# Products with C and drives with B over both channel halves in one VectorE instruction, GpSimd on the last state group, and another step list

## The chip, the cores and the metric

The kernel runs on one core of a Trainium2 chip. The metric is the device time of one execution in microseconds. The kernel before took 2538.3 us as the median of three runs (2537.08 to 2540.64).

## The reference

The network takes 64 images and, for each, 128 text vectors. It cuts an image into 8x8 patches, projects them to 64 tokens of 128 channels, adds a class token and a position factor, and appends the text: 193 tokens of 128 channels for each image. What follows is a Mamba block, a layer norm, self-attention with 8 heads, a layer norm, a feed-forward layer with GELU, a layer norm, and a mixture of 16 experts of which each image takes one. The part that the change touches is the scan over the tokens with 256 inner channels and 16 states:

```python
def step(h, t):
    dt_t, B_t, C_t, u_t = t
    h = jnp.exp(dt_t[:, :, None] * A) * h + (dt_t * u_t)[:, :, None] * B_t[:, None, :]
    return (h, jnp.einsum('bdn,bn->bd', h, C_t))
```

For each channel and state there are a decay (`exp(dt * A)`), a drive (`dt * u * B`), the recurrence, a product with C, and the sum over the states.

## The kernel before, in words

Everything is float32. The work goes by pairs of images: 32 pairs, 2 x 193 = 386 columns (W) each, the channels on the partitions. The 256 inner channels are two halves of 128 (H2), the 16 states four groups of four (NG = 4, CH = 4). A chunk c (0 to 7) is one half (c % 2) of one state group (c // 2): 4 x 386 = 1544 elements on each partition. The tile hst has four slots for chunks (c % 4), so that slot c is used again by chunk c + 4.

A chunk goes through five steps. ScalarE makes its decays (`C dec c`, L468, four instructions into one of two buffers). The drive (`C drv c`, the product of dtu and the replicated B) is made by VectorE for the chunks in ON_DVE (L59, L953), and by GpSimd in two halves a and b (L341) for the other two, 5 and 7. VectorE scans (`C scan c`, L968) and multiplies with C (`C hc c`, L980). TensorE adds the four states into PSUM with eight matmuls against the identity (`C sum c`, L578, tile yp), which counts y_mm up and gives the slot free. After all eight sums, `C g` (L986) multiplies yp with the gate z, and `C out` projects.

B and C of a state group are replicated over the partitions by two transfers on SyncE's queue (`F bc 0` to `C bc 3`, L311) into one of two buffers of bc_rep (group % 2). A load waits until the products with C of the group two before it have been made (hc_done).

GpSimd has four drive parts in each pair, the first half of attention's output scaling (`A o0`, L348), the sum into outb (`E out`, L354), and the load of the chosen expert (`E wsel`). Each drive part waits for dtu, for B, for its slot (y_mm) and for a counter called window. VectorE counts that up with a 1x1 memset (L1002) right ahead of each of the four maxima of attention (`A max00`, `A max01`, `A max10`, `A max11`, L1003), which read PSUM. The k-th drive part of a pair needs the k-th of the maxima of the pair before.

The order of the work is written out in ORDER (L76): each entry names a step and how many rounds its pair lags behind. Every engine walks through the same list and issues its own steps in this order, and semaphores tie the engines together. Each engine is in order, so a step that waits holds all that stands behind it on its engine. The names of other steps that are spoken of below:

- VectorE: `K pos` (tokens), `F x0` (first layer norm, three instructions), `F poly0`, `F poly1`, `F dtl`, `F dts`, `F dtu` (softplus and dt*u), `A nrm` and `E2 nrm`, `E3 nrm`, `E4 xm` (ends of the other layer norms), `E hh` (residual), `A qaug0`, `A qaug1` (adds the turned maxima to q), `B o1`, `E msum`, `E top`, `E gate`, `E gbc`, `E gbias` (choice of the expert).
- TensorE: `F in_u`, `F in_z`, `F xp`, `F dt`, `A qk`, `A v`, `A s..` (scores), `A mt.` (transposes of the maxima), `A st..` (scores turned), `A pv.`, `B sel1`, `C out`, `C skip`, `B ao`, `E f1a`, `E f1b`, `E f2` (feed-forward), `E gbm` (broadcast of the gates), `E y2`, `K mm.` (patch projection), and the means and variances of the layer norms.
- ScalarE: the squares, reciprocal roots, exponentials, SiLU and GELU, and copies out of PSUM.

## Time and profile before

| | |
|---|---|
| median of three runs | 2538.3 us (2537.08 to 2540.64) |
| the profiled execution's own time | 2537.42 us |
| its span, first to last instruction | 2535.5 us |
| mean granted TensorE clock | 0.977 of full speed |
| VectorE busy | 2332.0 us, 92% |
| TensorE matmuls busy | 2293.9 us, 90% |
| ScalarE busy | 1625.4 us, 64% |
| GpSimd busy | 493.0 us, 19% |
| transfers | 275.01 MB, 108 GB/s on average |

Busy time counts an instruction from its start to its end; neighbours on one engine can overlap by a little, so the distance between two starts says what an instruction costs in a row of them. A note in brackets behind a row of a timeline gives the idle time ahead of it and what ended it. "x2" is two like instructions shown as one, with their common duration. In the rows PE is TensorE, DVE VectorE, ACT ScalarE, POOL GpSimd, SP SyncE.

### The profile page before, as it was taken

The numbers are of one execution on the slowest core, as the hardware profiler recorded it, in microseconds if no ns is written. First come the engines' busy times: TensorE is split into PE (matmuls) and PEld (weight loads), VectorE is DVE, ScalarE is ACT, GpSimd is POOL, SyncE is SP. The second block draws the span as 40 slices with busy tenths as digits, with TensorE's granted clock in tenths as the row PEclk, the third lists the DMA queues.
The fourth block names the chain that finished last, engine by engine and source line by source line (L and its number), as shares of the span: only waits on it lengthen the run. The fifth ranks groups of instructions, "written<-read, shape, count | busy, mean of one in ns | idle before, by whom it ended". The sixth has DMA issues, their size and how long they took to land. (4 is left out here: it accounts for less than half of the span.)

```text
span 2535.5 us, 35146 instructions
## 1 busy us (share of the span) xinstructions
PE 2293.9 (90%) x13210; PEld 1360.5 (54%) x13210; DVE 2332.0 (92%) x2219; ACT 1625.4 (64%) x2758; POOL 493.0 (19%) x292
## 2 busy tenths in 40 slices
PE   5779999999999999999999999999999999999875
PEld 4345555555555555555555555555555555555442
DVE  2999999999999999999999999999999999999941
ACT  2457666667766666766666776666677666667642
POOL 0221212222121222121122212122221212221210
PEclk8899999999999999999999999999999999999986
DMA  3332333323233332333332323233233333322200
GB/s 116 125 129 101 131 108 118 123 87 132 106 130 109 107 119 102 124 114 120 118 107 103 117 104 133 106 128 114 87 131 106 130 109 107 129 92 108 87 9 11
DMA packets 69116, 275.01 MB, mean 108 GB/s; under 512 B 8539, under 2 KB 30948, under 8 KB 65252
## 3 DMA queue, kind: packets, MB, share of 16 engines
q1 hardware_dynamic: 66900, 268.55, 29.7%
q0 software_dynamic: 2048, 4.23, 0.6%
q8 instruction: 104, 1.70, 0.3%
q14 instruction: 64, 0.52, 0.1%
HBM read 258.52 MB, written 14.23 MB: 108 GB/s over the span
## 5 line engine op out<-in xcount | busy, mean ns | idle before, releaser
L968 DVE TENSOR_TENSOR_SCAN hst<-dec,hst 128x1544 f32<-128x1544 f32 x256 | 859.0, 3366 | 2.4 <-POOL hst L341 2.3
L578 PE MATMUL yp<-hst,ident_s 128*128 128x386 f32 x2048 | 730.8, 499 | 12.3 <-DVE hst L980 12.2
L341 POOL TENSOR_TENSOR hst<-dtu,bc_rep 128x772 f32<-128x772 f32 x128 | 368.1, 2876 | 1880.1 <-DVE mark_s L1002 1781.9
L468 ACT ACTIVATE dec<-dt,a_neg 128x384 f32<-128x384 f32 x1024 | 541.1, 605 | 46.4 <-DVE hst L968 37.0
L578 PEld LDWEIGHTS yp<-hst,ident_s 128*128 128x128 f32 x2048 | 379.1, 191 | 286.6 <-issue 39.7
L980 DVE TENSOR_TENSOR hst<-hst,bc_rep 128x1544 f32<-128x1544 f32 x256 | 456.8, 1785 | 0.1
L953 DVE TENSOR_TENSOR hst<-dtu,bc_rep 128x1544 f32<-128x1544 f32 x192 | 358.1, 1879 | 0.3
L495 ACT ACTIVATE pT<-ap 128x1544 f32<-128x1544 f32 (+1 forms) x128 | 186.3, 1455 | 235.1 <-PE ap L578 235.1
L1003 DVE TENSOR_REDUCE negm<-ap 128x8 f32<-128x1544 f32 (+1 forms) x128 | 225.0, 1758 | 23.9 <-issue 23.9
L578 PE MATMUL fe<-x,tap_s 128*128 128x386 f32 x512 | 177.4, 499 | 6.1 <-DVE x L835 6.1
L578 PE MATMUL fe<-x_t,tokw_s 112*128 112x128 f32 x1344 | 168.5, 283 | 2.0 <-ACT dt L437 1.7
L578 PEld LDWEIGHTS fe<-x_t,tokw_s 112*128 112x128 f32 x1344 | 161.6, 197 | 9.8 <-issue 9.2
L578 PE MATMUL ap<-kT,qT 32*128 32x193 f32 (+1 forms) x2048 | 117.2, 342 | 52.0 <-DVE negm L1003 48.9
L578 PEld LDWEIGHTS ap<-kT,qT 32*128 32x128 f32 (+1 forms) x2048 | 74.1, 158 | 128.9 <-DVE negm L1003 87.4
L578 PEld LDWEIGHTS fe<-x,tap_s 128*128 128x128 f32 x512 | 95.1, 191 | 88.2 <-DVE x L835 25.8
L522 ACT ACTIVATE hid<-fe,colt 128x386 f32<-128x386 f32 x128 | 71.2, 581 | 101.5 <-PE fe L578 100.9
L578 PE MATMUL ap<-qT,kT 32*128 32x193 f32 (+1 forms) x2048 | 118.6, 346 | 12.7 <-ACT pT L495 6.5
L547 ACT ACT_TABLE_LOAD x99 | 127.0, 1283 | 1.8
L578 PE MATMUL fe<-h,w_s 128*128 128x386 f32 x256 | 98.6, 509 | 24.7 <-ACT zs L422 20.6
L578 PE MATMUL ap<-pT,v_s 128*32 128x193 f32 (+1 forms) x2048 | 99.4, 334 | 14.7 <-ACT pT L495 14.6
L527 ACT ACTIVATE lge<-lgm 1x32 f32<-1x32 f32 x32 | 7.3, 228 | 158.7 <-DVE lgm L1060 158.7
L578 PEld LDWEIGHTS ap<-qT,kT 32*128 32x128 f32 (+1 forms) x2048 | 74.9, 160 | 57.5 <-issue 34.4
(148 smaller groups left out, 2961.2 us busy)
## 6 DMA issues: line engine op xcount, KB each, us to landing
bc_rep<-bc_scratch SPq DMA_DIRECT2D x256, 772.0 KB, 5.2
x_t<-in_xh SPq DMA_DIRECT2D x32, 1176.0 KB, 10.1
h_scratch<-h_new SPq DMA_DIRECT2D x32, 193.0 KB, 2.6
h_res<-h_scratch SPq DMA_DIRECT2D x32, 193.0 KB, 5.4
out<-outb SPq DMA_DIRECT2D x32, 193.0 KB, 2.2
wsel<-in_wexp POOLq DMA_DIRECT2D x64, 64.5 KB, 2.1
h_new<-in_txt SPq DMA_DIRECT2D x32, 128.0 KB, 5.4
bc_scratch<-xd SPq DMA_DIRECT2D x32, 48.2 KB, 1.5
```

The lines of the kernel that those rows point to most:

```text
L341: pool.tensor_tensor(hst[:, c % SLOTS, j0:j0 + HALF, :], dtu[:, par, half:half + 1, :].to_broadcast([128, HALF, W]), bc_rep[:, g % 2, 0, j ...
L468: last = A(dec[:, slot, j, :, 1:T], src, ACT.Exp, scale=a_neg[:, k:k + 1])
L495: A(pT[0:n, t, :, :].rearrange("p (g e) q -> p g (e q)", g=4), ap[0:n, :, 0:W], ACT.Exp).then_inc(s["p_done"], 1)
L522: A(hid[:, j, :], fe[:, j % 2, 0:W], ACT.Gelu, bias=col("b1", j)).then_inc(s["gelu_done"], 1)
L527: A(lge[:, :, :], lgm[:, :, :], ACT.Exp).then_inc(s["lge_done"], 1)
L547: act.preload_act_table_set(want)
L578: return pe.matmul(out_ps, lhsT, rhs, start=first, stop=last)
L953: V.tensor_tensor(hst[:, c % SLOTS, :, :], dtu[:, par, half:half + 1, :].to_broadcast([128, NG, W]), bc_rep[:, g % 2, 0, :, :], ALU.mult). ...
L968: V.tensor_tensor_scan(x, dec[:, slot, :, :, :].rearrange("p j b t -> p (j b t)"), x, 0.0, ALU.mult, ALU.add).then_inc(s["scan_done"], 1)
L980: V.tensor_tensor(x, x, bc_rep[:, g % 2, 1, :, :], ALU.mult).then_inc(s["hc_done"], 1)
L1003: V.tensor_reduce(negm[0:n, t, :, :, HD].rearrange("p e g -> p g e"), ap[0:n, :, 0:W].rearrange("p g (e k) -> p g e k", e=GRP), AX.X, ALU. ...
```

## The change

GpSimd drives the two chunks of the last state group (6 and 7) and VectorE chunks 0 to 5. VectorE's drives are grouped by state group in DRIVES: (0, 1), (2, 3) and (4, 5), each one instruction of 2 x 1544 = 3088 elements over two slots of hst, with dtu of both halves and B repeated over the halves. The product with C is likewise made once for each state group, over both slots, after the scans of both chunks (`C hc g` with g from 0 to 3; drives are named by their first chunk). The semaphores drive_done and hc_done count these instructions, and so all that wait for them: the loads of B and C, the state sums, ScalarE's write into dtu. The drive parts on GpSimd are 6a, 6b, 7a and 7b and wait for the four maxima in this order. ORDER is replaced as a whole, with other places for many steps.

```diff
--- before.py
+++ after.py
@@ -56,9 +56,13 @@
 EPS = 1e-5
 SMALL = 1 / 64
 SLOTS = 4
-ON_DVE = (0, 1, 2, 3, 4, 6)
+ON_DVE = (0, 1, 2, 3, 4, 5)
 ON_POOL = tuple(c for c in range(NCH) if c not in ON_DVE)
 HALF = NG // 2
+DRIVES = tuple(d for g in range(CH) for d in (
+    ((H2 * g, H2 * g + 1),) if H2 * g in ON_DVE and H2 * g + 1 in ON_DVE else
+    tuple((c,) for c in (H2 * g, H2 * g + 1) if c in ON_DVE)))
+DRIVE_OF = {c: k for k, d in enumerate(DRIVES) for c in d}
 LN_2, LN_3 = -0.49997422, 0.32797226
 ROOT = LN_3 ** 0.5
 SHIFT = LN_2 / (2 * ROOT)
@@ -74,28 +78,26 @@
 
 
 ORDER = (
-    ("K x", 2), ("C bc 2", 3), ("K txt", 1), ("C bc 3", 3), ("E out", 6), ("E store", 6), ("F bcst", 2),
-    ("F bc 0", 2), ("E hres", 4), ("C drv 7a", 3), ("A o0", 4), ("C drv 7b", 3), ("E wsel", 5), ("F hstore", 1),
-    ("F bc 1", 2), ("F x0", 1), ("E2 sq", 4), ("A nrm", 3), ("E2 rstd", 4), ("C dec 3", 2), ("E2 nrm", 4),
-    ("C hc 1", 2), ("C drv 2", 2), ("A qk", 3), ("C drv 3", 2), ("F u", 1), ("C scan 2", 2), ("F in_z", 1),
-    ("A qk_ev", 3), ("A v", 3), ("F zs", 1), ("A v_ev", 3), ("E f1a", 4), ("C scan 3", 2), ("A s00", 3),
-    ("C sum 1", 2), ("E ga", 4), ("C hc 2", 2), ("E f1b", 4), ("A max00", 3), ("E gb", 4), ("C drv 5a", 2),
-    ("A s01", 3), ("C hc 3", 2), ("C dec 4", 2), ("E f2", 4), ("C drv 4", 2), ("A max01", 3), ("C drv 5b", 2),
-    ("E3 sq", 4), ("C dec 5", 2), ("E3 var", 4), ("C sum 2", 2), ("C scan 4", 2), ("E3 rstd", 4), ("A mt0", 3),
-    ("F xp", 1), ("A qaug0", 3), ("C dec 6", 2), ("E3 nrm", 4), ("C drv 6", 2), ("A st00", 3), ("C sum 3", 2),
-    ("A pr00", 3), ("E hh", 4), ("C scan 5", 2), ("F xd", 1), ("A st01", 3), ("F dt", 1), ("A pr01", 3),
-    ("F sp_v", 1), ("C hc 4", 2), ("A pv0", 3), ("F sp_e", 1), ("C scan 6", 2), ("E4 mean", 4), ("A o_ev0", 3),
-    ("C dec 7", 2), ("A sel0", 3), ("C sum 4", 2), ("E4 sq", 4), ("F poly0", 1), ("C hc 5", 2), ("F sp_q", 1),
-    ("E4 var", 4), ("A rd0", 3), ("A s10", 3), ("F poly1", 1), ("F sp_l", 1), ("C sum 5", 2), ("C hc 6", 2),
-    ("E4 rstd", 4), ("A max10", 3), ("E4 xm", 4), ("A s11", 3), ("E msum", 4), ("A max11", 3), ("E lg", 4),
-    ("C sum 6", 2), ("E top", 4), ("F dtl", 1), ("A mt1", 3), ("E lge", 4), ("E gate", 4), ("A qaug1", 3),
-    ("E gbm", 4), ("A st10", 3), ("C scan 7", 2), ("K mm0", 0), ("A pr10", 3), ("K mm1", 0), ("A st11", 3),
-    ("E gbc", 4), ("F dts", 1), ("A pr11", 3), ("C hc 7", 2), ("E y2", 4), ("K mm2", 0), ("F dtu", 1), ("A pv1", 3),
-    ("E gbias", 4), ("C drv 0", 1), ("C sum 7", 2), ("B o_ev1", 3), ("C dec 0", 1), ("K pos", 0), ("C drv 1", 1),
-    ("B sel1", 3), ("C dec 1", 1), ("C g", 2), ("C out", 2), ("C scan 0", 1), ("E outa", 4), ("B rd1", 3),
-    ("F mean", 0), ("C skip", 1), ("A sq", 2), ("B o1", 3), ("F sq", 0), ("C hc 0", 1), ("C dec 2", 1), ("F var", 0),
-    ("A var", 2), ("B ao", 3), ("C scan 1", 1), ("F rstd", 0), ("C sum 0", 1), ("A rstd", 2), ("E2 var", 3),
-    ("F in_u", 0),
+    ("K x", 1), ("C bc 2", 2), ("K txt", 0), ("E hres", 4), ("C bc 3", 2), ("C scan 4", 2), ("E3 rstd", 4),
+    ("A max01", 3), ("C dec 6", 2), ("E3 nrm", 4), ("A mt0", 3), ("F xd", 1), ("E hh", 4), ("A qaug0", 3),
+    ("C drv 6b", 2), ("F bcst", 1), ("C scan 5", 2), ("A st00", 3), ("F dt", 1), ("A pr00", 3), ("F sp_v", 1),
+    ("A st01", 3), ("C scan 6", 2), ("C sum 3", 2), ("A pr01", 3), ("F sp_e", 1), ("A pv0", 3), ("F poly0", 1),
+    ("C hc 2", 2), ("F sp_q", 1), ("E4 mean", 4), ("A o_ev0", 3), ("E4 sq", 4), ("A sel0", 3), ("E4 var", 4),
+    ("A rd0", 3), ("A s10", 3), ("F poly1", 1), ("F bc 0", 1), ("E store", 5), ("E4 rstd", 4), ("C sum 4", 2),
+    ("A max10", 3), ("A o0", 3), ("F sp_l", 1), ("C drv 7a", 2), ("E4 xm", 4), ("A s11", 3), ("C dec 7", 2),
+    ("E msum", 4), ("F dtl", 1), ("E lg", 4), ("C sum 5", 2), ("A max11", 3), ("C drv 7b", 2), ("E top", 4),
+    ("A mt1", 3), ("F dts", 1), ("E lge", 4), ("E gate", 4), ("E wsel", 4), ("A qaug1", 3), ("E gbm", 4),
+    ("K mm0", 0), ("C scan 7", 2), ("A st10", 3), ("K mm1", 0), ("A pr10", 3), ("E gbc", 4), ("F dtu", 1),
+    ("A st11", 3), ("C hc 3", 2), ("E y2", 4), ("A pr11", 3), ("K mm2", 0), ("A pv1", 3), ("C drv 0", 1),
+    ("C sum 6", 2), ("B o_ev1", 3), ("C dec 0", 1), ("C sum 7", 2), ("C dec 1", 1), ("K pos", 0), ("E gbias", 4),
+    ("C scan 0", 1), ("F hstore", 0), ("F bc 1", 1), ("E outa", 4), ("B sel1", 3), ("F mean", 0), ("B rd1", 3),
+    ("C out", 2), ("C g", 2), ("E out", 4), ("F sq", 0), ("C dec 2", 1), ("B o1", 3), ("C scan 1", 1), ("F var", 0),
+    ("A sq", 2), ("F rstd", 0), ("A var", 2), ("B ao", 3), ("F x0", 0), ("A rstd", 2), ("C skip", 1), ("C drv 2", 1),
+    ("E2 sq", 3), ("E2 var", 3), ("F in_u", 0), ("E2 rstd", 3), ("C dec 3", 1), ("A nrm", 2), ("E2 nrm", 3),
+    ("C hc 0", 1), ("A qk", 2), ("F u", 0), ("F in_z", 0), ("A qk_ev", 2), ("C scan 2", 1), ("A v", 2), ("F zs", 0),
+    ("C sum 0", 1), ("A v_ev", 2), ("C scan 3", 1), ("A s00", 2), ("E f1a", 3), ("C sum 1", 1), ("A max00", 2),
+    ("E ga", 3), ("C hc 1", 1), ("E f1b", 3), ("E gb", 3), ("A s01", 2), ("E f2", 3), ("C drv 4", 1), ("C dec 4", 1),
+    ("E3 sq", 3), ("C dec 5", 1), ("E3 var", 3), ("C sum 2", 1), ("F xp", 0), ("C drv 6a", 1),
 )
 LAG = {"K": -1, "F": 0, "C": 1, "A": 2, "B": 3, "E": 3}
 LAGS = tuple(lag for _, lag in ORDER)
@@ -298,13 +300,13 @@
 
             def bc_store(f, par):
 
-                waits(("xd_evac", 2 * f + 2), ("hc_done", NCH * (f - 1)))
+                waits(("xd_evac", 2 * f + 2), ("hc_done", CH * (f - 1)))
                 sp.dma_start(bc_dram[par], xd[32:64, :]).then_inc(s["bc_out"], 16)
 
             def bc_load(g):
                 def f(m, par):
 
-                    used = NCH * m + H2 * (g - 1)
+                    used = CH * m + g - 1
                     waits(*([("bc_out", 16 * m + 16)] if g == 0 else []), ("hc_done", used))
                     for k in range(2):
                         rows = bc_dram[par, k * NS + NG * g:k * NS + NG * g + NG, :]
@@ -442,7 +444,7 @@
 
             def sp_square(f, par):
                 act.wait_ge(s["lp_step"], 3 * f + 1)
-                need(act, "drive_done", len(ON_DVE) * (f - 1))
+                need(act, "drive_done", len(DRIVES) * (f - 1))
                 need(act, "drv_done", 2 * len(ON_POOL) * (f - 1))
                 A(dtu[:, par, :, :], sp_c[:, :, :], ACT.Square, bias=shift_s[:, :], scale=ROOT).then_inc(s["sq_step"], 1)
 
@@ -666,7 +668,7 @@
                 half, g, slot = c % H2, c // H2, c % SLOTS
 
                 def f(m, _):
-                    pe.wait_ge(s["hc_done"], NCH * m + c + 1)
+                    pe.wait_ge(s["hc_done"], CH * m + g + 1)
                     for j in range(NG):
                         last = mm(yp[:, half, 0:W], ident_s[:, :], hst[:, slot, j, :], False,
                                   g == CH - 1 and j == NG - 1)
@@ -941,17 +943,24 @@
                                 ).then_inc(s["dtu_done"], 1)
 
 
-            def drive(c):
-
-                half, g = c % H2, c // H2
+            def drive(chunks):
+
+                c0, c1, g = chunks[0], chunks[-1], chunks[0] // H2
 
                 def f(m, par):
                     V.wait_ge(s[f"b_in{g % 2}"], 16 * (CH // 2 * m + g // 2 + 1))
-                    if c == ON_DVE[0]:
+                    if c0 == 0:
                         V.wait_ge(s["dtu_done"], m + 1)
-                    need(V, "y_mm", NCH * m + c - SLOTS + 1)
-                    V.tensor_tensor(hst[:, c % SLOTS, :, :], dtu[:, par, half:half + 1, :].to_broadcast([128, NG, W]),
-                                    bc_rep[:, g % 2, 0, :, :], ALU.mult).then_inc(s["drive_done"], 1)
+                    need(V, "y_mm", NCH * m + c1 - SLOTS + 1)
+                    if c0 < c1:
+                        V.tensor_tensor(hst[:, c0 % SLOTS:c1 % SLOTS + 1, :, :],
+                                        dtu[:, par, :, :].unsqueeze(2).to_broadcast([128, H2, NG, W]),
+                                        bc_rep[:, g % 2, 0, :, :].unsqueeze(1).to_broadcast([128, H2, NG, W]), ALU.mult
+                                        ).then_inc(s["drive_done"], 1)
+                    else:
+                        half = c0 % H2
+                        V.tensor_tensor(hst[:, c0 % SLOTS, :, :], dtu[:, par, half:half + 1, :].to_broadcast([128, NG, W]),
+                                        bc_rep[:, g % 2, 0, :, :], ALU.mult).then_inc(s["drive_done"], 1)
                 return f
 
             def scan(c):
@@ -961,7 +970,7 @@
                     n = NCH * m + c
                     V.wait_ge(s["dec_done"], n + 1)
                     if c in ON_DVE:
-                        V.wait_ge(s["drive_done"], len(ON_DVE) * m + ON_DVE.index(c) + 1)
+                        V.wait_ge(s["drive_done"], len(DRIVES) * m + DRIVE_OF[c] + 1)
                     else:
                         V.wait_ge(s["drv_done"], 2 * (len(ON_POOL) * m + ON_POOL.index(c) + 1))
                     x = hst[:, c % SLOTS, :, :].rearrange(flat)
@@ -969,15 +978,15 @@
                                          ALU.add).then_inc(s["scan_done"], 1)
                 return f
 
-            def times_c(c):
-                g = c // H2
+            def times_c(g):
+                c0 = H2 * g
 
                 def f(m, _):
-                    V.wait_ge(s["scan_done"], NCH * m + c + 1)
-                    if c % H2 == 0:
-                        V.wait_ge(s[f"c_in{g % 2}"], 16 * (CH // 2 * m + g // 2 + 1))
-                    x = hst[:, c % SLOTS, :, :]
-                    V.tensor_tensor(x, x, bc_rep[:, g % 2, 1, :, :], ALU.mult).then_inc(s["hc_done"], 1)
+                    V.wait_ge(s["scan_done"], NCH * m + c0 + H2)
+                    V.wait_ge(s[f"c_in{g % 2}"], 16 * (CH // 2 * m + g // 2 + 1))
+                    x = hst[:, c0 % SLOTS:c0 % SLOTS + H2, :, :]
+                    V.tensor_tensor(x, x, bc_rep[:, g % 2, 1, :, :].unsqueeze(1).to_broadcast([128, H2, NG, W]), ALU.mult
+                                    ).then_inc(s["hc_done"], 1)
                 return f
 
             def gated(m, par):
@@ -1091,7 +1100,7 @@
                  "E hh": add_res,
                  "E4 xm": xm_out, "E msum": pool_tokens,
                  "E top": top, "E gate": gate_out, "E gbc": gate_copy, "E gbias": gate_bias}
-                | {f"C drv {c}": drive(c) for c in ON_DVE} | {f"C scan {c}": scan(c) for c in range(NCH)} | {f"C hc {c}": times_c(c) for c in range(NCH)}
+                | {f"C drv {d[0]}": drive(d) for d in DRIVES} | {f"C scan {c}": scan(c) for c in range(NCH)} | {f"C hc {g}": times_c(g) for g in range(CH)}
                 | {f"A max{b}{t}": maxima(b, t) for b in range(PAIR) for t in range(2)}
                 | {f"A qaug{b}": q_augment(b) for b in range(PAIR)} | {"B o1": o_second})
```

## Rows read from the trace of the kernel before

**Rows 1.** stretches: us, busy PE, PEld, DVE, ACT, POOL, clock, DMA share
```profile
1120.00:1680.00 560.00, 526.21 (x3104) 311.94 (x3102) 544.60 (x517) 377.51 (x641) 121.71 (x72) 1.00 0.32 113
```

**Rows 2.** VectorE's groups by shape: busy us, mean ns; idle us before, releaser
```profile
L968 DVE TENSOR_TENSOR_SCAN hst<-dec,hst 128x1544 f32<-128x1544 f32 x256 | 859.0, 3366 | 2.4 <-POOL hst L341 2.3
L980 DVE TENSOR_TENSOR hst<-hst,bc_rep 128x1544 f32<-128x1544 f32 x256 | 456.8, 1785 | 0.1
L953 DVE TENSOR_TENSOR hst<-dtu,bc_rep 128x1544 f32<-128x1544 f32 x192 | 358.1, 1879 | 0.3
...
L1012 DVE TENSOR_TENSOR qT<-qT,ap 128x386 f32<-128x386 f32 x64 | 34.6, 541 | 18.9 <-PE ap L726 18.9
...
L986 DVE TENSOR_TENSOR ypd<-yp,zs 128x772 f32<-128x772 f32 x32 | 30.7, 960 | 37.7 <-PE yp L578 37.7
```

**Rows 3.** GpSimd's timeline, one pair: start us, duration us, line, operation
```profile
1197.37 1.68 POOL L341 TENSOR_TENSOR hst<-dtu,bc_rep 128x772 f32<-128x772 f32 x1 [38.55 <-DVE mark_s L1002]
1202.54 6.26 POOL L341 TENSOR_TENSOR hst<-dtu,bc_rep 128x772 f32<-128x772 f32 x1 [3.50 <-DVE mark_s L1002]
1208.76 1.00 POOL L354 TENSOR_TENSOR outb<-outb,hh 128x386 f32<-128x386 f32 x1
...
1271.83 1.68 POOL L341 TENSOR_TENSOR hst<-dtu,bc_rep 128x772 f32<-128x772 f32 x1 [38.56 <-DVE mark_s L1002]
```

**Rows 4.** VectorE's timeline, one pair
```profile
1203.95 3.36 DVE L968 TENSOR_TENSOR_SCAN hst<-dec,hst 128x1544 f32<-128x1544 f32 x1
1207.80 0.56 DVE L1012 TENSOR_TENSOR qT<-qT,ap 128x386 f32<-128x386 f32 x1 [0.49 <-PE ap L726]
1208.27 0.61 DVE L835 SCALAR_TENSOR_TENSOR cen<-fe,bias_c,sq 128x386 f32<-128x386 f32 x1
1208.80 2.58 DVE L953 TENSOR_TENSOR hst<-dtu,bc_rep 128x1544 f32<-128x1544 f32 x1
...
1211.84 3.36 DVE L968 TENSOR_TENSOR_SCAN hst<-dec,hst 128x1544 f32<-128x1544 f32 x1
...
1231.50 0.53 DVE L1012 TENSOR_TENSOR qT<-qT,ap 128x386 f32<-128x386 f32 x1
...
1258.31 1.76 DVE L980 TENSOR_TENSOR hst<-hst,bc_rep 128x1544 f32<-128x1544 f32 x1
1259.99 3.44 DVE L953 TENSOR_TENSOR hst<-dtu,bc_rep 128x1544 f32<-128x1544 f32 x2
...
1273.24 1.90 DVE L980 TENSOR_TENSOR hst<-hst,bc_rep 128x1544 f32<-128x1544 f32 x1
```

**Rows 5.** VectorE's timeline while the pipeline fills
```profile
90.73 6.35 DVE L980 TENSOR_TENSOR hst<-hst,bc_rep 128x1544 f32<-128x1544 f32 x2
97.01 1.75 DVE L953 TENSOR_TENSOR hst<-dtu,bc_rep 128x1544 f32<-128x1544 f32 x1
98.86 3.38 DVE L968 TENSOR_TENSOR_SCAN hst<-dec,hst 128x1544 f32<-128x1544 f32 x1
```

**Rows 6.** GpSimd's timeline while the pipeline fills
```profile
90.22 5.24 POOL L341 TENSOR_TENSOR hst<-dtu,bc_rep 128x772 f32<-128x772 f32 x2 [89.64 <-PE yp L578]
```

**Rows 7.** TensorE's timeline around mt0 (transposes of negm)
```profile
1204.66 2.76 PE L578 MATMUL yp<-hst,ident_s 128*128 128x386 f32 x8
1207.26 0.50 PE L726 MATMUL ap<-ident_s,negm 128*128 128x128 f32 x4
1207.69 1.51 PE L578 MATMUL fe<-u,xw_s 128*64 128x386 f32 x4
```

**Rows 8.** TensorE's timeline, gbm (the gates' broadcast)
```profile
1231.63 0.38 PE L578 MATMUL fe<-gate,ones_s 1*128 1x2 f32 x2 [0.56 <-DVE gate L1069]
```

**Rows 9.** TensorE's timeline, f1a and s01 with the waits before them
```profile
1266.15 1.53 PE L578 MATMUL fe<-h,w_s 128*128 128x386 f32 x4 [0.71 <-ACT zs L422]
...
1273.37 0.88 PE L578 MATMUL ap<-kT,qT 32*65 32x193 f32 x16 [0.73 <-DVE negm L1003]
```

**Rows 10.** transfers: size and us from issue to landing
```profile
bc_rep<-bc_scratch SPq DMA_DIRECT2D x256, 772.0 KB, 5.2
```

## The prediction

> **What bounds the kernel now.** I read the busy time by stretch first, then the instruction groups of VectorE, then the timelines of single engines over one pair of images. In the middle 560 us VectorE is busy 544.60 and TensorE 526.21, both at a granted clock of 1.00 [rows 1]: VectorE fills 97% and TensorE 94%, so neither has much room and each can become the limit of the other. The groups show VectorE's largest work: 256 scans of 3366 ns, 256 products with C of 1785 ns and 192 drives (dtu times B) of 1879 ns; its two steady waits are g for the last state sum (37.7 us, 1.18 a pair) and qaug for the turned maxima (18.9 us, 0.59 a pair) [rows 2]. The same step of GpSimd returns after 1271.83 - 1197.37 = 74.46 us [rows 3]: that is the period of a pair, and 31 of them make up 2308 of the 2535.5 us. All below is per pair, and x31 at the end; what is at the two ends of the run I leave unchanged, since all lags between the stages are the same in the new list once it is rotated to the old one's start.
>
> In starts and not durations, a product of 1544 elements takes 1259.99 - 1258.31 = 1.68 us where its duration is 1.76 [rows 4]: consecutive instructions overlap by about 0.07 us, and a scan of 3.36 comes to 3.29.
>
> Port. GpSimd's drive parts take 1.68 us beside the maxima, but one part of each pair takes 6.26, because a scan began 1.41 us after it; the scan kept its 3.36 us [rows 3, 4]. When GpSimd's sum into outb (1.00 us) started 0.04 us before a drive, the drive took 2.58 instead of 1.75, a loss of 0.83 [rows 3, 4]. The product after max00 loses 0.15 in the same way, 1.90 against 1.75 [rows 4]. So GpSimd costs VectorE 0.98 us a pair now. While the pipeline fills, two drive parts issued back to back while a scan runs (5.24 us) took turns with two products: 6.35 us where two in a row take 3.44, so 1.46 us for each part [rows 4 to 6].
>
> **The change, part by part.** (a) Merging. Four pairs of products with C and three pairs of drives become one instruction each; elements stay. From qaug's 541 ns for 386 elements [rows 2] to the product's 1.76 us for 1544 [rows 4] an element costs 1.05 ns, so 1544 are 1.62 us and the part that goes is 1.68 - 1.62 = 0.06 us, seven times: -0.45 us. Bounds: if all of 1785 - 1620 = 165 ns were fixed, -1.15; if the pattern with an operand repeated over both halves costs what it saves, 0. I take the spacing, since these instructions follow each other without a gap. Against it, drv 4 now stands directly ahead of scan 4, and E3 nrm directly ahead of hh. A drive with its scan right behind spaces 98.86 - 97.01 = 1.85 instead of 1.68 [rows 5]; two such places, +0.3 (ends 0 and 0.35).
>
> (b) Waits on VectorE. The 1.18 before g should go: hc 3 is now followed by drv 0 (3.3), two small steps (0.6) and scan 0 (3.3) before g, 7.2 us, against two sums of 1207.26 - 1204.66 = 2.6 us each [rows 7]. New small ones come where B o1 waits for ScalarE's reciprocal behind sum 6, sum 7 and sel1, and where x0 follows scan 1 earlier than before; I take 0.95 for both (an estimate of the size of the present waits, ends 0.3 and 1.8).
> VectorE alone would then take 74.46 - 0.98 (port) - 1.77 (waits) - 0.45 + 0.3 + 0.95 = 72.5.
>
> (c) TensorE's order. Follow the chain that goes through both engines, from the end of the gate step (G = 0). TensorE is then handed gbm and runs without a break to mt0, which VectorE's qaug0 needs. Today gbm starts at 1231.63 and the next mt0 at 1207.26 + 74.46 = 1281.72, 50.1 us later [rows 7, 8]. The new list puts one more sum into this stretch (sum 6: +2.65 with the handing over), and xp ahead of mt0 (1.51 less the overlap, +1.43) [rows 7]; the waits of f1a (0.71) and s01 (0.73) go, since sum 0 and sum 1 now stand before them [rows 9]: 52.8. With 0.13 to gbm and 0.54 from mt0 to qaug0 (1207.80 - 1207.26) [rows 4, 7, 8], qaug0 starts at 53.5. From qaug0 to the end of the gate it is 1231.50 - 1207.80 = 23.7 today; drv 6, E3 nrm and hh leave it (3.6), three products become one (3 x 1.68 to 3.29, -1.75), dts with its 772 elements comes in (at the price above, +0.87): 19.25 [rows 4]. The loop is 72.75, just over VectorE's own 72.5. Without GpSimd, the change would give 1.7 a pair, 53 us.
>
> (d) GpSimd. It drives chunks 6 and 7 instead of 5 and 7. Chunk 5 takes the slot that sum 1 frees, ahead of max00; chunk 6 takes the one that sum 2 frees, which needs the merged product hc 1, and that stands behind max00. So 6a can't run beside max00 any more, though its counter allows it. Sum 2 and xp are the last two ahead of mt0 (52.9), so sum 2 ends at 51.5. The part 6a starts at 51.65, when max01 is ending, and holds the port through E3 nrm (an operand from PSUM) and into hh. VectorE, 0.2 ahead of the chain there (72.5 against 72.75), would start hh at 52.75 and must wait until 53.2. hh ends 53.75, qaug0 54.2; 6b takes its turn after hh and, by the 1.46 above [rows 5, 6], scan 5 starts at 55.2 instead of 53.95. That costs 1.25 a pair, and scan 6 then finds both parts. Bounds: 0.65, since the stretches that are free of two SBUF operands (max01 1.67, nrm 0.5, qaug 0.45) are 0.65 short of two parts of 1.65 even in the best phase; and 3.3, if both parts stay behind scan 5 and scan 6 stands waiting. What goes: the 0.98 of today, since outb's sum now comes while scan 0, then g with its PSUM operand, run. A o0 now stands ahead of 7a and may meet the merged product or poly1: 0 or, as outb's sum, 0.83; I take 0.15, since it waits for ScalarE's reciprocal and by then max10, which leaves the port free, should be near.
>
> (e) SyncE's queue. hc 1 as a whole now frees the buffer of group 1 for the load of group 3, and its B is wanted by GpSimd's 6a, where drv 6 of VectorE wanted it: hc 1 ends near 43.8, two transfers of 5.2 us land by 50 even one behind the other [rows 10], and 6a starts at 51.65. Nothing for it; if that cover of 1.7 us goes, all that is lost falls on 6a and so on scan 6. In the queue the store of outb and the load of h_res change places with the loads of B and C; what they wait for (outb's sum, the hh of the pair before) is long done in either list, and each transfer has several microseconds of room. ScalarE is busy 377.51 of 560 us [rows 1], and its decays keep their places ahead of the scans: nothing.
>
> Sum: 72.75 + 1.25 + 0.15 = 74.15, 0.3 less than 74.46; x31 = -10 us. The profiled execution took 2537.42 (span 2535.5 and 1.9 around it), 0.9 below the median 2538.3; against the median that is 2528.
>
> The Trainium skill (SBUF — State Buffer, section "SBUF: two separate sides") says that of GpSimd's instruction and a VectorE one with two SBUF inputs, whichever starts first has the shared port for its whole length. The drive of 2.58 us agrees, the scan of 3.36 us that overtook a part begun 1.41 us earlier does not. By the rule alone, the cost in (d) stays at 1.25; by the scan's row it is the first rival.
>
> **Rivals.** (1) Slower: the overtaking. If scan 5 gets ahead of 6b as scan 4 gets ahead of 5b today, 6b runs only after it and scan 6 stands idle for a whole part. qaug0 ends 54.2, scan 5 57.5, 6b 59.1, scan 6 62.4, and 12.2 us of work to the gate: 74.6, +4 us in all. If 6a is held back too, 3.2 us of idle: 53.95 + 3.3 + 3.2 + 3.3 + 12.2 = 76.0, +48 us. Middle 2563. The point from which it decides: GpSimd costing more than 74.46 - 72.75 = 1.7 a pair. For it: 32 parts of 6.26 us; against: scan 5 is preceded by hh, which took turns, and in the fill parts issued back to back did so as well [rows 5, 6].
> (2) Good phase: TensorE reaches sum 2 before scan 4 ends, 6a fits beside max01 and only 6b meets hh: 0.65 to 0.9 instead of 1.4, 73.5 a pair, 2508; with no loss at all 2485. For it: my 51.5 for sum 2 lies only 1.1 behind scan 4's end; against: two sums are added to TensorE's chain.
> (3) TensorE's chain is longer than I count, as sums in pairs leave nothing to fill the wait between squares and variances: 1 us more, 75.2, 2561.
> (4) The change doesn't do what it says, and the merged instruction saves nothing: 0.45 back, 74.6, 2542. For it: no row has the pattern; against: the drives' repeated operand adds nothing today, 1.75 beside 1.76 [rows 4, 5].
>
> **Chances.** The forecast 0.38, (1) 0.25, (2) 0.23, (3) 0.07, (4) 0.07. What this kernel's measurement can tell from no change is about 0.2%, 5 us. The forecast's own range is 2515 to 2543; about 0.25 of it lies on the faster side by more than that. With (2): faster 0.48; with (1), (3) and part of (4): slower 0.37; within, 0.15. The range to 8 in 10 reaches from most of (2) to most of (1): 2488 to 2568.
>
> **What would show it.** Right: products and drives of 3.29 us spacing; no idle before g; 6a starting within 1 us of sum 2's end and after max01's start; hh or scan 5 stretched by 0.5 to 1.5 us; period near 74.1. Wrong: idle before scan 6 put down to GpSimd's hst (rival 1); 6a wholly inside max01 (2); idle at qaug0, st00 or in_u on TensorE's account of over 1 us (3); merged instructions above 3.4 us (4).

## The result, and the profile after

The changed kernel takes 2565.9 us (2561.47 to 2571.11), the kernel before 2539.5 us in the same comparison: a ratio of 1.0105 (95% interval 1.0083 to 1.0127), 1% slower. The forecast was 2528 us. The profiled execution of the changed kernel took 2561.47 us, with a span of 2559.6, against 2537.42 and 2535.5 before.

First VectorE's groups by shape in the changed kernel (busy us, mean ns; idle us before, releaser), which answer to [rows 2]:

```profile
L977 DVE TENSOR_TENSOR_SCAN hst<-dec,hst 128x1544 f32<-128x1544 f32 x256 | 886.8, 3484 | 20.1 <-ACT dec L470 17.4 <-POOL hst L343 2.2
L988 DVE TENSOR_TENSOR hst<-hst,bc_rep 128x3088 f32<-128x3088 f32 x128 | 430.6, 3364 | 0.0
L956 DVE TENSOR_TENSOR hst<-dtu,bc_rep 128x3088 f32<-128x3088 f32 x96 | 323.1, 3365 | 0.1
L1012 DVE TENSOR_REDUCE negm<-ap 128x8 f32<-128x1544 f32 x64 | 112.8, 1763 | 54.1 <-issue 54.1
...
L1021 DVE TENSOR_TENSOR qT<-qT,ap 128x386 f32<-128x386 f32 x64 | 34.3, 535 | 1.1 <-PE ap L728 1.1
```

The merged instructions are what was expected, 3364 ns where two took 3570. The wait of 0.59 us a pair at qaug is gone, and so is the one at g, which is no longer among the large ones. A scan takes 3484 ns on average instead of 3366: that is the port. And max00 and max10 have 54.1 us of waits, where they had 19.9 before, nearly all of that at the end of the run.

The period of a pair, from one max00 to the next, shows the pattern. Before, it was 74.46 us, and from the eleventh pair on every sixth took 74.75. In the changed kernel it alternates from the sixth pair on: 74.12, 76.08, 74.13, 76.06, 74.14, 76.05, and so on until the pipeline drains. Half of the pairs meet the forecast of 74.15 us; the other half take 1.9 us more. Over the middle 26 pairs the means are 75.03 and 74.51 us.

What is different in the long pairs is TensorE's clock. Stretches of 2 us of a long pair of the changed kernel (TensorE's view: length, matmuls busy, granted clock, DMA share, GB/s):

```profile
1292.00:1294.00 2.00, 1.07 (x13) 1.00 0.00 0
1294.00:1296.00 2.00, 2.00 (x20) 0.85 0.10 25
1296.00:1298.00 2.00, 1.97 (x18) 0.50 0.00 0
1298.00:1300.00 2.00, 2.00 (x4) 0.50 0.00 0
1300.00:1302.00 2.00, 2.00 (x5) 0.50 0.00 0
1302.00:1304.00 2.00, 2.00 (x34) 0.94 0.00 0
```

The granted clock drops to 0.50, the lower of its two levels (1.2 instead of 2.4 GHz), for nearly 7 us. TensorE's timeline in the same pair, from mt0 on:

```profile
1287.27 0.92 PE L580 MATMUL fe<-sq,mean_w 128*128 128x386 f32 x2 [0.68 <-ACT sq L395]
1288.02 2.76 PE L580 MATMUL yp<-hst,ident_s 128*128 128x386 f32 x8
1290.71 1.51 PE L580 MATMUL fe<-u,xw_s 128*64 128x386 f32 x4
1292.16 0.56 PE L728 MATMUL ap<-ident_s,negm 128*128 128x128 f32 x4
1293.64 0.94 PE L580 MATMUL ap<-qT,kT 32*128 32x193 f32 x16 [0.93 <-DVE qT L1021]
...
1297.71 5.08 PE L580 MATMUL yp<-hst,ident_s 128*128 128x386 f32 x8
```

Sum 3 takes 5.08 us there. In the pair before it, which had the same two waits of 0.68 and 0.93 us, the sum takes 2.87:

```profile
1219.51 0.94 PE L580 MATMUL ap<-qT,kT 32*128 32x193 f32 x16 [0.93 <-DVE qT L1021]
1220.27 1.46 PE L580 MATMUL fe<-xd,dtw_s 9*128 9x386 f32 x4
1222.09 0.89 PE L580 MATMUL ap<-qT,kT 32*65 32x193 f32 x16 [0.36 <-ACT pT L497]
1222.90 2.87 PE L580 MATMUL yp<-hst,ident_s 128*128 128x386 f32 x8
```

VectorE's timeline in the changed kernel: first a short pair, and last the max10 of the long one.

```profile
1212.31 3.38 DVE L977 TENSOR_TENSOR_SCAN hst<-dec,hst 128x1544 f32<-128x1544 f32 x1 [0.26 <-ACT dec L470]
...
1217.93 1.06 DVE L837 SCALAR_TENSOR_TENSOR hh<-cen,colt,h_res 128x386 f32<-128x386 f32 x1
...
1219.38 7.65 DVE L977 TENSOR_TENSOR_SCAN hst<-dec,hst 128x1544 f32<-128x1544 f32 x2
...
1243.85 3.36 DVE L988 TENSOR_TENSOR hst<-hst,bc_rep 128x3088 f32<-128x3088 f32 x1
1247.13 3.35 DVE L956 TENSOR_TENSOR hst<-dtu,bc_rep 128x3088 f32<-128x3088 f32 x1
...
1251.37 3.38 DVE L977 TENSOR_TENSOR_SCAN hst<-dec,hst 128x1544 f32<-128x1544 f32 x1 [0.37 <-ACT dec L470]
...
1307.63 1.76 DVE L1012 TENSOR_REDUCE negm<-ap 128x8 f32<-128x1544 f32 x1 [1.85 <-issue]
```

hh takes 1.06 instead of 0.61, and scans 5 and 6 together 7.65 instead of 6.63: 0.45 + 1.02 = 1.47 us go to GpSimd's parts 6a and 6b. The merged instructions follow each other at 3.28 us. In the long pair max10 stands 1.85 us, for scores that TensorE made late. GpSimd's timeline beside it:

```profile
1216.88 3.65 POOL L343 TENSOR_TENSOR hst<-dtu,bc_rep 128x772 f32<-128x772 f32 x2 [35.47 <-PE yp L580]
1230.98 1.54 POOL L350 TENSOR_TENSOR oT<-o_sb,rden 128x386 f32<-128x386 f32 x1 [10.44 <-ACT rden L515]
```

6a starts when sum 2 is done, at the end of max01 (1215.61 to 1217.29), where the forecast had put it. A o0 gives way and costs VectorE nothing.

So the 24.1 us between the two spans are made up of three things. The undisturbed period gives 0.34 x 26 = 9 us back in the middle 26 pairs. The falls of the clock cost (75.03 - 74.12) x 26 = 24 us there, where those of the kernel before cost 1. From the thirtieth max00 to the end, the last pairs and the draining of the pipeline, the run takes 230.4 instead of 220.6 us, 10 more; the filling takes 1 more.

### The profile page after: what moved, and what is told of

Read it like the earlier page. It is cut to its first block, busy times and chain, and to the rows that moved or that the text cites. A ratio compares the mean times of both kernels' runs of the same rounds, so it can differ in the third digit from the quotient of the medians.

```text
span 2559.6 us, 34828 instructions
## 1 busy us (share of the span) xinstructions
PE 2325.9 (91%) x13210; PEld 1379.3 (54%) x13210; DVE 2342.5 (92%) x1995; ACT 1639.1 (64%) x2758; POOL 378.0 (15%) x292
## 4 chain that ended last, share of the span: by engine, by line
PE 48%; DVE 24%; issue 17%; ACT 10%; POOL 1%; DMA 0%; SPq 0%; DVEq 0%; POOLq 0%; ACTq 0%
PE fe L580 19%; PE ap L580 15%; PE yp L580 14%; DVE hst L977 9%; DVE hst L988 4%; ACT dec L470 4%; DVE dtu L837 2%; ACT L549 2%; ACT hid L524 1%; DVE dt L938 1%; ACT sq L395 1%; DVE cen L837 1%; DVE hh L837 1%; DVE xm L837 1%; DVE qT L1021 1%
## 5 line engine op out<-in xcount | busy, mean ns | idle before, releaser
L977 DVE TENSOR_TENSOR_SCAN hst<-dec,hst 128x1544 f32<-128x1544 f32 x256 | 886.8, 3484 | 20.1 <-ACT dec L470 17.4
L580 PE MATMUL yp<-hst,ident_s 128*128 128x386 f32 x2048 | 754.0, 515 | 10.2 <-DVE hst L988 10.2
L580 PEld LDWEIGHTS yp<-hst,ident_s 128*128 128x128 f32 x2048 | 394.5, 199 | 296.1 <-issue 62.7
L988 DVE TENSOR_TENSOR hst<-hst,bc_rep 128x3088 f32<-128x3088 f32 x128 | 430.6, 3364 | 0.0
L343 POOL TENSOR_TENSOR hst<-dtu,bc_rep 128x772 f32<-128x772 f32 x128 | 235.9, 1853 | 1277.5 <-PE yp L580 1095.6
L956 DVE TENSOR_TENSOR hst<-dtu,bc_rep 128x3088 f32<-128x3088 f32 x96 | 323.1, 3365 | 0.1
L580 PE MATMUL fe<-x_t,tokw_s 112*128 112x128 f32 x1344 | 174.4, 283 | 2.0 <-ACT dt L439 1.7
L580 PE MATMUL ap<-qT,kT 32*128 32x193 f32 (+1 forms) x2048 | 132.7, 377 | 47.9 <-DVE qT L1021 32.8
L580 PEld LDWEIGHTS ap<-qT,kT 32*128 32x128 f32 (+1 forms) x2048 | 81.5, 173 | 88.8 <-DVE qT L1021 39.1
L580 PEld LDWEIGHTS ap<-kT,qT 32*128 32x128 f32 (+1 forms) x2048 | 74.3, 159 | 74.8 <-issue 51.0
L580 PE MATMUL fe<-sq,mean_w 128*128 128x386 f32 x192 | 84.8, 524 | 23.5 <-ACT sq L395 23.5
```

The costliest lines, as they stand in the source:

```text
L343: pool.tensor_tensor(hst[:, c % SLOTS, j0:j0 + HALF, :], dtu[:, par, half:half + 1, :].to_broadcast([128, HALF, W]), bc_rep[:, g % 2, 0, j ...
L580: return pe.matmul(out_ps, lhsT, rhs, start=first, stop=last)
L956: V.tensor_tensor(hst[:, c0 % SLOTS:c1 % SLOTS + 1, :, :], dtu[:, par, :, :].unsqueeze(2).to_broadcast([128, H2, NG, W]), bc_rep[:, g % 2, ...
L977: V.tensor_tensor_scan(x, dec[:, slot, :, :, :].rearrange("p j b t -> p (j b t)"), x, 0.0, ALU.mult, ALU.add).then_inc(s["scan_done"], 1)
L988: V.tensor_tensor(x, x, bc_rep[:, g % 2, 1, :, :].unsqueeze(1).to_broadcast([128, H2, NG, W]), ALU.mult).then_inc(s["hc_done"], 1)
```

## The experiments

Theory: the clock is what separates the measured time from the forecast; the rest of the chain is as it was worked out. Rival: the alternation comes from something with two copies, and the clock only follows it. Beside that I tested the terms of the sum, one by one.

**The clock: two matmuls that nobody reads.** On constants, into PSUM that is free at that moment:

```diff
 def var(k, bank, sq_t):
...
+        if k == 3:
+            mm(bank, center_w[:, :], w1_flat[:, 0:W])
         pe.wait_ge(s[f"ln{k}_sq"], r + 1)
...
 def scores_t(b, t):
...
+        if b == 0:
+            mm(ap[:, 3, 0:W], center_w[:, :], w1_flat[:, 0:W])
         pe.wait_ge(s["qaug_done"], PAIR * a + b + 1)
```

(`w1_flat` is w1_s with its last two dimensions taken as one; the second matmul is in the branch t == 0.)

> The changed kernel, and in each pair two more matmuls of 386 columns on constants, whose results nobody reads: one ahead of the variance var3, where TensorE stands 0.68 us for ScalarE's square, and one behind mt0, where it stands 0.93 us for qaug0. Theory (the clock): in the changed kernel every second pair takes 76.06 us instead of 74.12, because TensorE's granted clock falls to half for some 7 us after these two gaps. With the gaps filled the granted clock stays at 1.00 in the middle of the run, all pairs take 74.1 to 74.3 us, and the time is 2566 - 30 = 2536 us (2530 to 2545). Rival (two alternating buffers): each second pair waits for something that has only two copies, the clock is a follower of it; the 76.06 stays, and the time is 2566 or, with the longer work on TensorE, 2575.

2542.0 us (ratio to before 1.0019, 1.0010 to 1.0029), 24 us less than the changed kernel, for more work. The pairs without a fall take 74.12 us, as in the changed kernel; about one in three takes 74.79, and none 76. At 1132 to 1136 us the clock fell for about half as long as in the changed kernel. The theory holds in that the clock is the cause and not a follower: no semaphore, no buffer and no order on any other engine was touched, and the alternation is gone. It does not hold in that the clock should have stayed up: the falls got shorter above all, with 10 in the middle of the run instead of 12. Between the profiled executions, some 17 of the 25 us come from the middle 26 pairs and 8 from the filling of the pipeline, where the granted clock is 0.95 instead of 0.93 up to the fourth max00.

The same two matmuls in the kernel before are the control:

> The kernel before with the same two added matmuls on constants (ahead of var3, and ahead of st00). It is the control of e1_keep: the granted clock of the kernel before stays at 1.00 in nearly all pairs, so there is nothing to give back. Theory (the clock): 2538 us, between -4 and +10 us, since TensorE's chain gets up to 0.7 us longer at st00, where no wait covers it. Rival (the added matmuls help by themselves, whatever the clock does): 2515 us, the 24 us that they gave the changed kernel.

2539.6 us, ratio 1.0008 (0.9995 to 1.0022): no change. The added matmuls don't help by themselves. They don't keep the clock up by themselves either: in the profiled execution six pairs took 75.59 us, where the kernel before has four of 74.75.

**The place of xp.**

```diff
-    ("C sum 2", 1), ("F xp", 0), ("C drv 6a", 1),
+    ("C sum 2", 1), ("C drv 6a", 1),
...
-    ("A mt0", 3), ("F xd", 1),
+    ("A mt0", 3), ("F xp", 1), ("F xd", 1),
```

> The changed kernel with one entry of the step list moved back: xp behind mt0, as in the kernel before. xp then fills TensorE's 0.93 us ahead of st00, and TensorE stands 0.85 us ahead of mt0 instead, for the end of max01. Theory A (the hole right behind the cheap transposes, after the 0.68 at var3, is what the clock falls after): fewer or no falls, 2536 to 2550 us. Theory B (the sum of the idle time of TensorE in this stretch counts, wherever it stands): the falls stay as they are, 2566 us.

2544.5 us, ratio 1.0023 (1.0011 to 1.0035), as theory A had it. This single entry gives back 21 us without any added work. Pairs take 74.13 us, and two in five 74.80. But the run doesn't separate the two theories cleanly: TensorE's waits in this stretch are 0.67 and 0.77 us here, against 0.68, 0.93 and 0.36 in the changed kernel, so their sum went down too.

The same move the other way, in the kernel before:

> The kernel before with one entry of the step list moved: xp ahead of mt0, as the changed kernel has it. Theory (the chain of both engines, from gbm through TensorE to mt0, then qaug0 and VectorE to the gate, sets the period of the kernel before too): qaug0's wait grows by xp's 1.43 us, of which the whole or nearly the whole is paid: 75.5 to 75.9 us a pair, 2570 to 2582 us, with further falls of the clock on top. Rival (VectorE's own work sets the period): the wait for g, 1.2 us now, shrinks by as much, 2538 to 2545 us.

2557.0 us, ratio 1.0077 (1.0060 to 1.0094), 75.23 us a pair: half of what the theory said, and clearly not the rival, whose 2538 to 2545 us it missed. VectorE's timeline shows why:

```profile
1216.81 0.56 DVE L1140 TENSOR_TENSOR qT<-qT,ap 128x386 f32<-128x386 f32 x1 [2.08 <-PE ap L854]
1217.28 0.61 DVE L963 SCALAR_TENSOR_TENSOR cen<-fe,bias_c,sq 128x386 f32<-128x386 f32 x1
1217.81 1.76 DVE L1081 TENSOR_TENSOR hst<-dtu,bc_rep 128x1544 f32<-128x1544 f32 x1
```

qaug0's wait grew from 0.49 to 2.08 [rows 4], by 1.59 us. The drive behind it takes 1.76 instead of 2.58, since GpSimd's sum into outb (1216.17 to 1217.17) now falls into the wait. 1.59 - 0.83 = 0.76, and the period grew by 75.23 - 74.46 = 0.77. So the chain through both engines does set the period of the kernel before; the wait for g, 1.20 us here too, did not shrink. And TensorE, which is busy for 522 us of the middle 560 here and for 531 in the changed kernel, kept its clock but for one pair; its waits ahead of var3 and behind mt0 are 0.67 and 0.65 us.

**The port: GpSimd's parts 6a and 6b cut short.**

```diff
+                    n = 8 if c == 6 else W
-                    pool.tensor_tensor(hst[:, c % SLOTS, j0:j0 + HALF, :],
+                    pool.tensor_tensor(hst[:, c % SLOTS, j0:j0 + HALF, 0:n],
```

(and likewise for the operands)

> The changed kernel, where GpSimd's drive parts of chunk 6 (6a and 6b) work on 8 of the 386 columns only; waits and counters stay. Theory (the port): 6a and 6b cost VectorE 0.45 us at hh and 1.0 us at scan 5, so the period of a pair falls by 1.45 to 72.7 us, and with the clock's loss as it is the time is 2566 - 45 = 2521 us; if TensorE's wait for qaug0 shrinks so far that the clock holds, 2490 us. Rival (TensorE is the bound): the chain through TensorE from gbm to mt0 sets the period, the period stays above 73.8 and qaug0 waits for mt0: 2555 us.

2526.3 us, ratio 0.9958 (0.9945 to 0.9970). Here hh takes 0.62, the two scans 6.63 us, and an undisturbed pair 72.87: 1.25 us less than 74.12. That is the theory on the size of the port's loss, in fact the forecast's own 1.25; of the 1.47 that VectorE gets back, 0.15 is lost again ahead of qaug0 and 0.05 ahead of max10. The total is neither 2521 nor 2490: the clock falls in two pairs of three, for 1.6 us each. With the stalls taken off VectorE, TensorE's clock fell more often, for about half as long each time.

**The merge alone, in the new order and in the old.**

```diff
+                        for c in (c0, c1):
+                            last = V.tensor_tensor(hst[:, c % SLOTS, :, :],
+                                                   dtu[:, par, c % H2:c % H2 + 1, :].to_broadcast([128, NG, W]),
+                                                   bc_rep[:, g % 2, 0, :, :], ALU.mult)
+                        last.then_inc(s["drive_done"], 1)
```

(the products with C in the same way)

> The changed kernel with each of its seven merged instructions of VectorE split again into two at the same place; semaphores, GpSimd's share and the step list stay. Theory: the merge is worth 0.07 us for each instruction that goes, 0.5 us a pair, so this is 15 us slower than the changed kernel, 2581 us (2576 to 2590), with spacings of 1.68 us. Rival: the merged form saves nothing, 2566 us. If the clock falls in more or fewer pairs, that shows in the periods and is to be taken off.

2567.9 us, ratio 1.0114 (1.0091 to 1.0136), against 1.0105 with the merge: no difference that this comparison can tell, and near the rival's 2566, not the theory's 2581. An undisturbed pair takes 74.20 instead of 74.12. The timeline of the split kernel:

```profile
1243.86 3.42 DVE L990 TENSOR_TENSOR hst<-hst,bc_rep 128x1544 f32<-128x1544 f32 x2
1247.21 3.43 DVE L957 TENSOR_TENSOR hst<-dtu,bc_rep 128x1544 f32<-128x1544 f32 x2
...
1251.38 3.38 DVE L978 TENSOR_TENSOR_SCAN hst<-dec,hst 128x1544 f32<-128x1544 f32 x1 [0.22 <-ACT dec L470]
```

Two products take 3.35 us from start to start, the merged one 3.28: 0.07 each, as worked out. But drv 0 starts later by 0.08 and scan 0 by 0.01, since the scan waits for ScalarE's decays in either kernel, 0.37 us in one and 0.22 in the other. Of seven savings of 0.07 us, one reaches the period: 0.08 us is the size of the one that stands between qaug0 and the gate, on the chain of both engines.

> The kernel before with the merge alone: products with C of each group and drives (0,1) and (2,3) in one instruction, GpSimd keeps chunks 5 and 7, and the old step list, in which each merged product stands at the place of the second of its two; on TensorE sum 0 moves behind A v and sum 6 ahead of sum 7, since they can't run earlier. Theory: VectorE saves 6 x 0.07 = 0.4 us a pair, 2527 us, if TensorE's sum 0 finds its place beside qk and v. Rival: sum 0 leaves a hole between the squares and variances on TensorE and stands ahead of the scores and f1a instead, so that max00 comes 1 to 2 us later or the clock falls: 2560 to 2590 us.

2905.6 us, ratio 1.1454. It is slower, as the rival had it, but by far more than its 2560 to 2590, and not where it said: 86.4 us a pair. Over 560 to 2240 us (TensorE, its weight loads, VectorE, ScalarE and GpSimd busy, granted clock) it reads:

```profile
560.00:2240.00 1680.00, 1450.26 (x7976) 872.68 (x7975) 1429.01 (x1202) 994.67 (x1680) 377.93 (x174) 0.93 0.28 98
```

VectorE and TensorE in one pair:

```profile
1480.00 1.76 DVE L1136 TENSOR_REDUCE negm<-ap 128x8 f32<-128x1544 f32 x1 [5.33 <-issue]
...
1505.43 0.96 DVE L1119 TENSOR_TENSOR ypd<-yp,zs 128x772 f32<-128x772 f32 x1 [5.17 <-PE yp L704]
```

```profile
1473.85 4.55 PE L704 MATMUL yp<-hst,ident_s 128*128 128x386 f32 x8 [4.47 <-DVE hst L1112]
```

VectorE stands 5.33 us ahead of max10 and 5.17 ahead of g (in the next pair 6.47 and 3.85), and not much ahead of max00, where the rival had looked. TensorE had stood 4.47 us for the merged product of group 2, with sum 4 ahead of the scores that max10 needs, and its clock is 0.93 over the whole stretch. The merge makes that sum wait for the product of two chunks, and in the old list the scores stand behind it on TensorE. So the merge needs some other order than this one; no other place for it in the old list was tried.

**Can the gain be had?** First with 6a and 6b moved up. Both kernels are that of the two added matmuls, with sum 2 ahead of f2 (and gone from its place behind var3) and 6a bound to max01:

```diff
-    ("E f1b", 3), ("E gb", 3), ("A s01", 2), ("E f2", 3),
+    ("E f1b", 3), ("E gb", 3), ("A s01", 2), ("C sum 2", 1), ("E f2", 3),
...
-                    need(pool, "window", 4 * (m - 1) + k + 1)
+                    need(pool, "window", 4 * (m - 1) + max(k, 1) + 1)
```

> The kernel of e1_keep (changed kernel with the two added matmuls); TensorE makes sum 2 ahead of f2, and GpSimd's part 6a waits for the start of max01 instead of max00. So 6a starts with max01 and ends with it, 6b follows from there, 1.1 us earlier than now. Theory (the port): hh still stands behind 6b, but scan 5 no longer behind a part: the start of scan 5 comes 0.3 to 0.4 us earlier, 73.75 us a pair, 2542 - 11 = 2531 us. Rival: f2, 2.6 us later, delays var3 and E3 nrm by more than is won: 2545 to 2560 us.

2565.9 us, ratio 1.0109: on the rival's side, and slower still than its 2545 to 2560. An undisturbed pair takes 74.57 us, and one in three, with a fall of the clock, 76.18. The second has `A qaug0` ahead of `E hh` as well:

> e7_sum2_early with qaug0 ahead of hh on VectorE: qaug0, which reads PSUM, runs beside 6b, and hh, with its two SBUF operands, after it. Theory (the port): both parts of chunk 6 fit beside max01, E3 nrm and qaug0; scan 5 starts 0.8 us earlier than in e1_keep, 73.3 us a pair, 2542 - 25 = 2517 us, faster than the kernel before. Rival: as in e7_sum2_early, the later f2 takes it back, or the clock falls more often with less work per time on TensorE's side of the chain: 2540 us or more.

2563.9 us, ratio 1.0100. The time is the rival's, but not by the clock: no fall comes in the middle of the run. The port is free, and yet the pair takes 75.05 us. Its VectorE:

```profile
1217.01 1.76 DVE L1140 TENSOR_REDUCE negm<-ap 65x8 f32<-65x1544 f32 x1
...
1220.16 0.62 DVE L965 SCALAR_TENSOR_TENSOR cen<-fe,bias_c,sq 128x386 f32<-128x386 f32 x1 [1.39 <-ACT sq L527]
1221.72 0.56 DVE L1149 TENSOR_TENSOR qT<-qT,ap 128x386 f32<-128x386 f32 x1 [0.94 <-PE ap L853]
1222.20 0.62 DVE L965 SCALAR_TENSOR_TENSOR hh<-cen,colt,h_res 128x386 f32<-128x386 f32 x1
1222.73 6.63 DVE L1105 TENSOR_TENSOR_SCAN hst<-dec,hst 128x1544 f32<-128x1544 f32 x2
```

hh is back to 0.62 and the scans to 6.63 us, but E3 nrm waits 1.39 for the reciprocal root, since f2 is later by a whole sum, and the turned maxima come later too. The next kernel moves ScalarE's decays of chunk 5 ahead of the square (`C dec 5` ahead of `E3 sq`) and xp behind mt0, without the matmul behind mt0:

> e8_qaug_first with ScalarE's decays of chunk 5 ahead of the square of the third layer norm instead of between it and its reciprocal root, with xp behind mt0, and without the added matmul ahead of st00. In e8_qaug_first both parts of chunk 6 ran without loss (3.33 us, the two scans 6.63), but E3 nrm stood 1.39 us for the reciprocal root, which stood behind the decays, and qaug0 another 0.94. Theory: these two waits were all that took the gain back; scan 5 starts 2.0 us earlier, 73.0 us a pair, 2564 - 62 = 2502 us. Rival (f2 behind sum 2 is too late as such): E3 nrm still waits for more than 0.5 us, and the clock falls more often with the holes: 2530 us or more.

2549.8 us, ratio 1.0057 (1.0037 to 1.0076), in the rival's range and far from the theory's 2502. E3 nrm waits only 0.50, but the clock falls once in nearly every pair, 0.98 in the middle, and these pairs take 75.0 us; the single one without a fall took 73.3.

The better place for sum 2 is between f2 and var3, where TensorE waits for ScalarE's square in any case. This run starts from the changed kernel again, and this is one of its four changes of places:

```diff
-    ("C dec 5", 1), ("E3 var", 3), ("C sum 2", 1),
+    ("C dec 5", 1), ("C sum 2", 1), ("E3 var", 3),
```

> The changed kernel with four changes of places and no added work: sum 2 between f2 and var3, into TensorE's hole of 0.68 us; 6a waits for the start of max01; qaug0 ahead of hh; xp behind mt0. Theory: sum 2 ends as max01 starts, so both parts of chunk 6 run beside max01, E3 nrm and qaug0 and take 0.6 us from VectorE instead of 1.45: 73.3 us a pair, and with no hole ahead of var3 and none ahead of st00 the clock stays at 1.00: 2566 - 30 - 25 = 2511 us. Rival: as the kernel needs less time per pair, TensorE gets new holes elsewhere and the clock falls, as with e4_small6: 2525 to 2540 us.

2521.9 us, ratio 0.9939 (0.9926 to 0.9953): faster than the kernel before, between the theory's 2511 and the rival's 2525. An undisturbed pair takes 73.27 us, as the theory said; 8 of the 31 periods are 74.3 us or longer, which is the rival's part. 6b still meets hh, which takes 1.13 us instead of 0.61; the scans behind it take their 6.63.

> e10_sum2_in_hole with xp ahead of mt0, as the changed kernel has it, and the one added matmul on constants behind mt0. In e10_sum2_in_hole TensorE stands 1.71 us ahead of mt0, for the end of max01, and the clock still falls in some pairs (73.27 us a pair, 74.4 to 74.6 in a pair with a fall). Theory (the clock falls after holes in this stretch): xp fills that hole, the added matmul the one behind mt0, the pairs stay at 73.3 us and falls get rarer; 2515 us (2510 to 2520). Rival (whichever stretch has the holes, the falls come as TensorE has little to do over a pair): as many falls, 2522 us, or 2525 if the added matmul stands in the way.

2507.4 us (2504.91 to 2508.59), ratio 0.9873 (0.9857 to 0.9890), 1.3% faster than the kernel before, and some 3 us below the theory's range. The period is 73.25 to 73.28 us in all pairs from the third to the twenty-ninth. TensorE and VectorE around mt0, and the middle of the run:

```profile
1195.22 0.56 PE L851 MATMUL ap<-ident_s,negm 128*128 128x128 f32 x4
1195.62 0.86 PE L703 MATMUL ap<-w_s,center_w 128*128 128x386 f32 x2
1196.43 0.94 PE L703 MATMUL ap<-qT,kT 32*128 32x193 f32 x16
```

```profile
1195.82 0.56 DVE L1147 TENSOR_TENSOR qT<-qT,ap 128x386 f32<-128x386 f32 x1 [0.60 <-PE ap L851]
1196.29 0.65 DVE L963 SCALAR_TENSOR_TENSOR hh<-cen,colt,h_res 128x386 f32<-128x386 f32 x1
1196.87 6.63 DVE L1103 TENSOR_TENSOR_SCAN hst<-dec,hst 128x1544 f32<-128x1544 f32 x2
```

```profile
1120.00:1680.00 560.00, 535.01 (x3202) 322.00 (x3203) 545.01 (x473) 386.87 (x658) 91.77 (x72) 1.00 0.33 115
```

The clock stays at 1.00 in the middle of the run, the added matmul fills TensorE's wait for qaug0, and the port takes 0.04 us. That isn't a gain in the period: qaug0 waits 0.60 us for mt0 instead, and the period is the 73.27 of the run above, not the 72.87 of the kernel with cut parts. What this last step gained is the pairs with a fall.

## Why the prediction was wrong

- **The step that failed: the clock.** The prediction read a granted clock of 1.00 in the middle of the run [rows 1] and carried it over to the changed kernel without a word. None of its four rivals has the clock falling. The runs show a clock at 0.50 for nearly 7 us in every second pair, and it cost 24 us, where the whole forecast was a gain of 10. The signs were there, if weak: the kernel before has four pairs of 74.75 us in the middle, with a short fall in them, and the move of xp, which I counted as +1.43 us of chain, also left TensorE waiting behind the transposes.
- **The ends.** The second term that failed: "I leave unchanged" was worth 10 us. In the last three pairs VectorE stands 33.0 us for the scores ahead of the maxima, 3.6, 8.2 and 13.9 at single ones, against 22.1 before. The split kernel's last stretch is longer still, 237 us, so it isn't the merge. The clock can hold a part only: it is 0.83 there against 0.84, and TensorE's matmuls are busy for 166.8 us against 161.5. In all profiled kernels with the new list the stretch takes 225 to 237 us, in those with the old list and without the merge 219 to 221, which points at the list or at the chunks that GpSimd has; it was not tested by itself and stays open.
- **The chain through both engines** (c) was right: undisturbed pairs take 74.12 where the sum said 74.15, and 72.87 with the port's loss taken away, where it said 72.75 and 0.15. The moved xp in the kernel before shows directly that this chain, and not VectorE's own work, sets the period.
- **VectorE's own sum** (a, b): 0.07 us for each merge was right, and 0.95 us of new waits too (0.26 at scan 4, 0.37 at scan 0, 0.32 at B o1), but the places were not: two of them are for ScalarE's decays, which the prediction had cost at nothing. They swallow most of the merge's saving, 0.08 of 0.45 us being left.
- **The port** (d): place and kind were right. 6a started at the end of max01, hh and then scan 5 took turns with the parts. VectorE lost 1.47 us, and taking the parts away shortened the period by the 1.25 of the forecast. Of the first rival, the overtaking, nothing was seen: scan 6 did not wait for GpSimd. A o0 cost nothing (0.15). The rule of the Trainium skill that the prediction weighed (SBUF — State Buffer, "SBUF: two separate sides") fits all of these; the scan that overtook a part [rows 3, 4] remains unexplained.
- **The rivals:** (2), the good phase, was not there by itself, but the last two experiments made it by moving sum 2 and qaug0 and binding 6a to max01. (3) and (4) were not seen in the new list.

## What to carry to other kernels

When two engines are both over 90% busy, work out the chain that goes through both and look at what each edit does on it: seven savings on the busier engine were worth one. Write down, as a term of its own, what a new order does to TensorE's clock: a wait of less than 1 us moved by one step cost 2 us in every second pair, and matmuls that nobody reads gave most of it back. And give GpSimd's work a place by the moment at which its input is ready, not by its counter alone: with the sum ahead of it moved by one place, its counter by one and qaug0 ahead of hh, the port's loss of 1.47 us a pair became 0.5, and the period 0.85 us shorter.

## What the runs showed of the hardware

- The granted clock fell to 0.50 for nearly 7 us in every second pair (150.2 us apart) in the changed kernel, and for about half of that in kernels with the same waits partly filled. What exactly it falls after is not settled. The falls begin right behind TensorE's waits of 0.68 and 0.93 us around xp and mt0, and filling these removes some 17 of the 24 us that they cost; but the kernel before with xp moved has waits of 0.67 and 0.65 us at the same places and a single fall in the middle of the run. Of two kernels with the same 1.66 us ahead of xp, which differ in the order of hh and qaug0 alone, one has a fall in every third pair (74.57 and 76.18 us) and the other (75.05) none. So the waits alone don't decide it, and why every second or third pair has the fall is open.
- A VectorE instruction of 3088 elements with an operand repeated over both halves takes 3.36 us, 3.28 from start to start, where two of 1544 take 3.35: the pattern costs nothing that shows.
- Two drive parts of GpSimd issued back to back take 3.33 us beside a reduction from PSUM and two instructions with a PSUM operand, and 3.65 when hh and a scan with two SBUF operands come between; VectorE then loses 0.45 and 1.02 us.
